# A cross-attention and mixture-of-experts block: the value bias moves from TensorE to VectorE, and three engines' programs are reordered

### What is the reference?

```python
# B=32 batches, S=112 queries, S2=375 keys, D=256; H=16 heads of 8, E=8 experts, top 2
hs = layernorm(x)
qp = relu(hs @ Wq + bias_q)
kp = relu(ctx @ Wk + bias_k)
vp = relu(ctx @ Wv + bias_v)                      # the value bias
logits = relu(qp @ kp.T) / sqrt(256) + mask
x = x + tanh(g0) * relu(logits @ vp)
hs = layernorm(x)
Q, K, V = hs @ q_w + q_b, hs @ k_w + k_b, hs @ v_w + v_b      # 16 heads
ao = softmax(Q K^T / sqrt(8)) @ V
mla_out = ao @ o_w + o_b
probs = softmax(mla_out @ router_w + router_b)    # top 2 of 8 experts
moe_out = combine(topk(probs), gelu(mla_out @ w1 + b1) @ w2 + b2)
x = x + tanh(g1) * (hs + 0.3 * moe_out)
```

### What does the change do?

The bias matmul goes away. VectorE adds the bias out of PSUM, and ScalarE applies relu in SBUF, later in its round. The copy of hsT moves from VectorE to ScalarE. In VectorE's round the first row maximum moves to the end of the round before, ahead of `hs`, the logits of the cross attention come ahead of the routing's first steps, and the places come after them; TensorE's matmuls for routing move behind the cross-attention scores. ScalarE's expert exponential moves behind the normalization. GpSimd computes `kx_lo` between the two scatters of a batch. TensorE's loop body holds eight batches; the other engines' holds two.

```diff
-        def pipeline(eng, iteration):
+        def pipeline(eng, iteration, step=2):
...
-            with eng.Fori(lo, hi - 1, 2) as i:
-                iteration(i, 0, lambda lag: True)
-                iteration(i + 1, 1, lambda lag: True)
+            with eng.Fori(lo, hi - step + 1, step) as i:
+                for k in range(step):
+                    iteration(i + k, k % 2, lambda lag: True)
...
@@ TensorE
-                    pe.wait_ge(s_vp_b, pos(i))
+                    pe.wait_ge(s_vb, pos(i))
...
-                    if d == 0:
-                        mm(o, one_r[:, 0:KP], bv_r[:], start=True, stop=False)
-                    mm(o, ctx_hi[:, u(0), d, c * KP:(c + 1) * KP], wv_hi[:, d, :], start=False, stop=False)
+                    mm(o, ctx_hi[:, u(0), d, c * KP:(c + 1) * KP], wv_hi[:, d, :], start=d == 0, stop=False)
...
@@ the block of routing matmuls (live(4): tri, one; live(3): rwf), now behind the scores into pm[1]
-                if live(3) or live(4):
-                    pe.wait_ge(s_vp_b, i + 1)
...
+                if live(3) or live(4):
+                    pe.wait_ge(s_vb, i + 1)
...
                     if live(0):
-                        pe.wait_ge(s_vp_a, i + 1)
+                        pe.wait_ge(s_va, i + 1)
...
-            pipeline(pe, iteration)
+            pipeline(pe, iteration, 8)
@@ ScalarE
+                if live(2):
+                    act.wait_ge(s_sub0, b(2) + 1)
+                    a(probs[:, 0:8, :], probs[:, 0:8, :], ACT.Exp, scale=float(KPH) ** -0.5).then_inc(s_exp0, 1)
                 if live(3):
                     act.wait_ge(s_aoT, b(3) + 1)
                     a(aoT[:, u(3), :], pm[1][:, 0:S], ACT.Copy).then_inc(s_aoT_sb, 1)
-                if live(2):
-                    act.wait_ge(s_sub0, b(2) + 1)
-                    a(probs[:, 0:8, :], probs[:, 0:8, :], ACT.Exp, scale=float(KPH) ** -0.5).then_inc(s_exp0, 1)
-                if live(0):
-                    act.wait_ge(s_vpa, i + 1)
-                    a(vp[:, u(0), 0:2, :].rearrange("p c n -> p (c n)"), pa[0:KP, 0, :], ACT.Relu).then_inc(s_vp_a, 1)
-                    act.wait_ge(s_vpb, i + 1)
-                    a(vp[:, u(0), 2, :], pa[0:KP, 1, 0:D], ACT.Relu).then_inc(s_vp_b, 1)
+                if live(1):
+                    act.wait_ge(s_hsT, b(1) + 1)
+                    a(hsT[:, u(1), :, :].rearrange("p c s -> p (c s)"), pm[0][:, 0:DC * S], ACT.Copy).then_inc(s_hsT_sb, 1)
...
-                if live(3):
-                    act.wait_ge(s_route, route(b(3), R_NMX))
-                    a(pe_[:, u(3), :], lg[:, u(3), :], ACT.Exp, bias=nmx[:, u(3), :], scale=1.0,
-                      accum_out=zs[:, u(3), :]).then_inc(s_pe, 1)
+                if live(0):
+                    act.wait_ge(s_va, i + 1)
+                    a(vp[:, u(0), 0:2, :], vp[:, u(0), 0:2, :], ACT.Relu).then_inc(s_vp_a, 1)
+                    act.wait_ge(s_vb, i + 1)
+                    a(vp[:, u(0), 2, :], vp[:, u(0), 2, :], ACT.Relu).then_inc(s_vp_b, 1)
...
+                if live(3):
+                    act.wait_ge(s_route, route(b(3), R_NMX))
+                    a(pe_[:, u(3), :], lg[:, u(3), :], ACT.Exp, bias=nmx[:, u(3), :], scale=1.0,
+                      accum_out=zs[:, u(3), :]).then_inc(s_pe, 1)
@@ VectorE
                 if live(2):
-                    largest(0)
                     dve.wait_ge(s_T0, pos(b(2)))
                     subtract(0, s_sub0)
-                if live(1):
-                    dve.wait_ge(s_hsT, b(1) + 1)
-                    v.tensor_copy(hsT[:, u(1), :, :].rearrange("p c s -> p (c s)"), pm[0][:, 0:DC * S]).then_inc(s_hsT_sb, 1)
                 if live(2):
-                    largest(1)
+                    largest(1, 2)
                     dve.wait_ge(s_T1, pos(b(2)))
                     subtract(1, s_sub1)
+                if live(0):
+                    dve.wait_ge(s_vpa, i + 1)
+                    v.tensor_tensor(vp[:, u(0), 0:2, :], pa[0:KP, 0, :].rearrange("p (c n) -> p c n", c=2),
+                                    bv[0:KP, :].unsqueeze(1).broadcast_to([KP, 2, D]), ALU.add).then_inc(s_va, 1)
+                    dve.wait_ge(s_vpb, i + 1)
+                    v.tensor_tensor(vp[:, u(0), 2, :], pa[0:KP, 1, 0:D], bv[0:KP, :], ALU.add).then_inc(s_vb, 1)
...
                 if live(2):
...
+                if live(1):
+                    largest(0, 1)
                 if live(0):
...
@@ GpSimd
-                    for k in range(2):
-                        g.indirect_dma_start(rows_d[:, :], bass.IndirectOffsetOnAxis(ap=slots[:, w, k:k + 1], axis=0),
-                                             row[:, w, k, :], None).then_inc(s_scat[w], 16)
+                    g.indirect_dma_start(rows_d[:, :], bass.IndirectOffsetOnAxis(ap=slots[:, w, 0:1], axis=0),
+                                         row[:, w, 0, :], None).then_inc(s_scat[w], 16)
...
+                if live(4):
+                    g.indirect_dma_start(rows_d[:, :], bass.IndirectOffsetOnAxis(ap=slots[:, w, 1:2], axis=0),
+                                         row[:, w, 1, :], None).then_inc(s_scat[w], 16)
```

More of the change, by code:

```diff
@@ L108, in flamingo_block @@
         bk = sb("bk", [128, DC])
-        bv_r = sb("bv_r", [128, D], F32R)
-        one_r = sb("one_r", [128, KP + 1], F32R)
+        bv = sb("bv", [128, D])
         maskT = sb("maskT", [KP, KC, S])
@@ L185, in flamingo_block @@
         fq_raw = free0[:, 0:DC * D].rearrange("p (c n) -> p c n", c=DC)
[L186 to L189, removed]
         wk = free0[:, 10 * D:12 * D].rearrange("p (c n) -> p c n", c=DC)
@@ L272, in flamingo_block @@
         s_setup = sem("s_setup")
-        s_bv = sem("s_bv")
         s_tanh = sem("s_tanh")
@@ L291, in flamingo_block @@
         s_vpb = sem("s_vpb")
+        s_va = sem("s_va")
+        s_vb = sem("s_vb")
         s_vp_a = sem("s_vp_a")
@@ L636, in value @@
                     o = pa[0:KP, c // 2, (c % 2) * D:(c % 2 + 1) * D]
-                    if d == 0:
-                        mm(o, one_r[:, 0:KP], bv_r[:], start=True, stop=False)
-                    mm(o, ctx_hi[:, u(0), d, c * KP:(c + 1) * KP], wv_hi[:, d, :], start=False, stop=False)
+                    mm(o, ctx_hi[:, u(0), d, c * KP:(c + 1) * KP], wv_hi[:, d, :], start=d == 0, stop=False)
                     mm(o, ctx_hi[:, u(0), d, c * KP:(c + 1) * KP], wv_lo[:, d, :], start=False, stop=False)
                     return mm(o, ctx_lo[:, u(0), d, c * KP:(c + 1) * KP], wv_hi[:, d, :], start=False, stop=d == DC - 1)
-                if static and i == 0:
-                    pe.wait_ge(s_bv, 4)
                 if live(0):
@@ L704, in iteration @@
                     last.then_inc(s_sc, 1)
+                if live(3) or live(4):
+                    pe.wait_ge(s_vb, i + 1)
+                if live(4):
+                    pe.wait_ge(s_route, route(b(4), R_OH))
+                    mm(pa[:, 1, P_EXP:P_EXP + E], tri[:, :], oh[:, u(4), :], start=True, stop=True)
+                    last = mm(pa[:, 1, P_EXP + E:P_EXP + 2 * E], one[:, :], oh[:, u(4), :], start=True, stop=True)
+                if live(3):
+                    pe.wait_ge(s_aoT_sb, b(3) + 1)
+                    last = mm(pa[0:S, 1, P_RT:P_RT + E], aoT[:, u(3), :], rwf[:, :], start=True, stop=True)
+                if live(3) or live(4):
+                    last.then_inc(s_rt, 1)
                 if live(1):
@@ L863, in _ @@
             last_aoT(X)
-            pe.wait_ge(s_vp_a, B)
+            pe.wait_ge(s_va, B)
             pe.wait_ge(s_avT_sb, X + 1)
@@ L874, in _ @@
             last.then_inc(s_qkv, 1)
-            pe.wait_ge(s_vp_b, B)
+            pe.wait_ge(s_vb, B)
             last_router(X)
@@ L969, in _ @@
             others = [
-                (gates[:], A["gates"], s_gates), (bk[:], A["bk"], s_gates), (bv, A["bv"].partition_broadcast(128), s_gates),
+                (gates[:], A["gates"], s_gates), (bk[:], A["bk"], s_gates), (bv[:], A["bv"].partition_broadcast(128), s_gates),
                 (wq[:], A["wq"].rearrange("(c p) n -> p c n", p=128), s_w), (bq[:], A["bq"], s_w),
@@ L1196, in rest_of_setup @@
             def rest_of_setup():
-                v.tensor_scalar(one_r[:], con[:, 0:KP + 1], 0.0, 1.0, ALU.mult, ALU.add)
                 dve.wait_ge(s_gates, 16 * 3)
[L1200 to L1206, removed]
                 dve.wait_ge(s_tanh, 1)
@@ L1227, in iteration, with largest @@
                 static = isinstance(i, int)
-                def largest(half_):
+                def largest(half_, lag):
                     g = slice(2 * half_, 2 * half_ + 2)
-                    dve.wait_ge(s_s, b(2) + 1)
-                    v.tensor_reduce(mx[:, u(2), 8 * half_:8 * half_ + 8],
+                    dve.wait_ge(s_s, b(lag) + 1)
+                    v.tensor_reduce(mx[:, u(lag), 8 * half_:8 * half_ + 8],
                                     sc4[0:S, g, 0:SH * S].rearrange("p g (j t) -> p g j t", j=SH),
@@ L1268, in iteration @@
                     split_weights()
```

(26 more changed lines are left out.)

### Where does the old version spend its time?

How to read it: one execution, slowest core, us unless ns; L and a number is a source line. 1 busy time by engine, 2 the same in 40 slices (tenths; PEclk the granted TensorE clock), 3 DMA queues, 4 the chain that set the end, 5 groups by cost and what they waited for, 6 DMA issues and landing times.

```text
span 712.6 us, 20127 instructions
## 1 busy us (share of the span) xinstructions
PE 651.0 (91%) x5705; PEld 583.5 (82%) x5706; DVE 483.4 (68%) x1621; ACT 411.4 (58%) x1029; POOL 379.3 (53%) x583
## 2 busy tenths in 40 slices
PE   1999999999999999999999999979799999999920
PEld 1899998899899989998998899844699999999820
DVE  4257888888888888888888888795243433333356
ACT  1367777777777777777777777634244444343300
POOL 2355767766676667676767676653133333333320
PEclk9999999999999999999999999999899999999975
DMA  6255611211121111111111110043544444444589
GB/s 189 97 197 176 241 37 43 63 35 38 38 63 35 38 42 58 35 41 44 53 35 41 46 51 14 15 91 58 171 162 160 163 158 166 154 157 158 183 239 330
DMA packets 57797, 73.25 MB, mean 103 GB/s; under 512 B 7845, under 2 KB 40483, under 8 KB 57635
## 3 DMA queue, kind: packets, MB, share of 16 engines
q1 hardware_dynamic: 40114, 46.41, 21.1%
q10 hardware_dynamic: 12576, 15.35, 6.5%
q0 software_dynamic: 5072, 11.08, 4.7%
HBM read 39.43 MB, written 17.78 MB: 80 GB/s over the span
## 4 chain that ended last, share of the span: by engine, by line
PE 89%; DMA 5%; issue 2%; ACT 1%; DVE 1%; ACTq 1%; POOL 1%; SPq 0%; POOLq 0%; DVEq 0%
PE sc L959 15%; PE pa L596 10%; PE pa L946 8%; PE sc L666 6%; PE pm L702 6%; PE pm L733 6%; PE pm L556 5%; PE pm L710 4%; PE pa L750 4%; PE sc L573 4%; PE pa L641 3%; PE pa L639 3%; PE pa L640 3%; DMA w<-y_d 3%; PE pm L712 2%; PE pa L638 2%
## 5 line engine op out<-in xcount | busy, mean ns | idle before, releaser
L1160 ACT ACTIVATE pT<-pa,b1T 128x128 f32<-128x128 f32 x252 | 72.1, 368 | 107.6 <-PE pa L946 107.5
L1730 POOL DMA_INDIRECT y_d<-vp,kpT x63 | 62.0, 983 | 125.2 <-DVE vp L1575 119.0
L959 PE MATMUL sc<-w,pT 128*128 x504 | 119.4, 380 | 0.7 <-ACT pT L1160 0.5
L959 PEld LDWEIGHTS sc<-w,pT 128*128 128x128 f32 x504 | 91.1, 191 | 11.0 <-issue 1.1
L1570 DVE TENSOR_TENSOR vp<-sc,b 128x256 f32<-128x256 f32 x63 | 26.8, 425 | 96.6 <-PE sc L959 96.6
L1666 POOL TENSOR_SCALAR kx_lo<-k_lo,con 128x112 fp32r<-128x112 f32 x124 | 68.5, 565 | 8.3 <-DVE k_lo L1319 7.2
L946 PEld LDWEIGHTS pa<-pT,w 128*128 128x128 f32 x504 | 67.6, 196 | 4.8 <-issue 1.7
L1657 POOL DMA_INDIRECT rows_d<-row,slots x56 | 55.5, 992 | 29.7 <-issue 24.8
L946 PE MATMUL pa<-pT,w 128*128 128x128 f32 x504 | 68.4, 280 | 1.0 <-DVE pT L1566 0.6
L1239 DVE TENSOR_TENSOR pT<-sc,mx 112x896 f32<-112x896 f32 x60 | 65.5, 1092 | 2.9
L1232 DVE TENSOR_REDUCE mx<-sc 112x8 f32<-112x896 f32 x60 | 64.9, 1082 | 0.5
(11 more groups left out here) (287 smaller groups left out, 1652.9 us busy)
## 6 DMA issues: line engine op xcount, KB each, us to landing
w<-w SPq DMA_DIRECT2D x59, 256.0 KB, 2.4
ctx_in<-in_ctx SPq DMA_DIRECT2D x32, 375.0 KB, 3.1
w<-in_w ACTq DMA_DIRECT2D x4, 2048.0 KB, 10.5
kpT<-rows_d SPq DMA_DIRECT2D x63, 65.0 KB, 1.9
xs<-in_x SPq DMA_DIRECT2D x32, 112.0 KB, 2.0
w<-y_d SPq DMA_DIRECT2D x16, 224.0 KB, 4.6
out<-xb ACTq DMA_DIRECT2D x16, 224.0 KB, 4.5
rows_d<-zrow SPq DMA_DIRECT2D x8, 260.0 KB, 4.7
```

The source lines that it names most:

```text
L959: last = mm(pt[:, v1, 0:D], hT[:, v1, f, :], w2[:, bass.ds(e, 1), f, :].rearrange("p o f -> p (o f)"), start=f == 0, stop=f == FC - 1)
L1160: last = a(hT[:, v, f, :], pa[:, v, f * TILE:(f + 1) * TILE], ACT.Gelu, bias=b1T[:, bass.ds(e, 1), f:f + 1].rearrange("p o f -> p (o f)"))
```

### How fast was the old version?

| what | value |
|---|---|
| time, median of 3 | 714.05 us |
| the profiled execution | 714.42 us, span of its core 712.6 us |
| TensorE busy, span | 651.0 us (91%) |
| TensorE busy, 240 to 310 us | 69.68 of 70 us |
| VectorE busy, 240 to 310 us | 59.22 of 70 us |
| ScalarE busy, 240 to 310 us | 51.68 of 70 us |
| GpSimd busy, 240 to 310 us | 48.49 of 70 us |
| VectorE's waits for q_hi, 130 to 424.8 us | 5.1 us in 21 waits |
| VectorE's waits for GpSimd's rstd, same stretch | 8.7 us in 21 waits |
| normalization on ScalarE, one (L1044) | 0.59 us |
| expert exponential on ScalarE, one (L1038) | 0.30 us, and 0.18 us for its accumulator |
| first stage | to about 440 us |

### What was predicted before the run?

TensorE set the pace before; VectorE and ScalarE were expected to become the limit. 714 us, plus 12 for longer rounds, less 3 for the end rounds, shorter setup and longer loop body, gave 723 us, range 704 to 731.

### Did it help?

Change in run time: +2.2%.

The changed kernel takes 728.38 us (median of 6 runs, 726.62 to 732.31), against 713.5 us: the ratio is 1.0217, with a 95% interval of 1.0189 to 1.0245. It is slower by 1.9 to 2.4%, and 728 lies in the predicted range of 704 to 731.

A forecast was written before the change was run, and what follows sets the result against it.

The forecast's parts named there:

- the longer body: TensorE's loop: with the shorter setup and the rounds at either end, said to give back 3 us.
- GpSimd's second scatter behind `kx_lo`: GpSimd's round: splitting the two scatters was said only to reorder an engine with slack; no cost was given.
- three bias matmuls fewer: TensorE, each batch: 0.35 us less, about 11 us over 32 batches, giving 703 us if TensorE stays the limit.
- VectorE and ScalarE become the limit: Batch stage: their round becomes 14.5 us against 14.04, TensorE waiting the difference; chance of slower 0.65.
- VectorE's round to 14.5 us: VectorE, once round in the new order: 10.4 us plus 4.1 us, against 14.04 us before.
- 12 us over 27 rounds: Batch stage: the longer round, 14.5 us against 14.04, adds 12 us over about 27 full rounds.
- the round before was taken as 14.04 us: Batch stage of the kernel before: 21 rounds in 294.8 us, the base the new round was compared with.
- from the second subtraction to the expert maximum: VectorE: bias additions, statistics, GpSimd's nmr, then ScalarE's normalization and expert exponential; 4.1 us against 2.75 before.
- From the expert maximum to the next second subtraction: VectorE: 11.38 us less the waits for q_hi and rstd and the hsT copy leaves 10.4 us.
- The bias itself: VectorE, behind the second subtraction: two bias additions of 768 elements, an estimated 0.94 us.
- The step that puts the expert exponential behind the normalization: ScalarE: normalization (0.59 us) now stands ahead of the expert exponential (0.30 and 0.18), which the expert maximum needs.

### Why was the prediction right, and where its account was wrong?

The prediction was 723 us, with 704 to 731 as its range. The time is 728.38 us. The direction and the range hold, but by luck: the largest terms of the sum do not.

**The main cause.** TensorE's loop body of eight batches costs 8 to 9 us of the 14.9 that the change loses. In the changed kernel with a body of two, nothing else altered, the time fell from 728.4 to 720.3 us; the kernel before with a body of eight alone rose from 714.2 to 723.4 us. At each of the two jumps back TensorE halts for 3.5 to 3.7 us while nothing that the profile shows holds it, and then runs at a lower granted clock: 0.54, mostly its 1.2 GHz level, in the 3.3 us behind the first halt, and 0.72 and 0.75 in the 3.4 and 3.0 us behind the second, where it is down to 0.50 for 2 us. Such a round takes 20 us instead of 14.1. The queue that loads instructions moved 27 packets between 110 and 400 us, against 1 in the kernel before and 2 in the changed kernel with a body of two, and exactly one packet in each halt; that TensorE waits for this fetch is inferred from it, and no run isolates it. The prediction took the longer body for a gain of a few tenths a round. That gain exists (rounds of 14.03 instead of 14.15 us in the kernel before, 2.5 us in all), but its two long rounds cost 11.7 us.

The Trainium skill, Runtime: NRT & Kernel Launch, section Instruction fetch mechanics, gives TensorE's instruction memory as 128 KiB or 2048 instructions, refilled in blocks of 16 KiB (256 instructions), and says that a taken branch whose target isn't in the current 2-page window has to fetch it before execution goes on. The trace agrees on the blocks (0.74 MB in 45 packets over the whole span are 16 KB each) and on a halt at the branch. An estimate by that page: 1,391 matmuls and loads in 70 us are about 280 a round, so 2,240 for eight rounds, more than 2048, and 560 for two. Those 560 are more than two blocks of 256, and yet the body of two moved only 1 or 2 packets in 290 us, so here the measurement fits the 2048 and not a window of two blocks. A body of four would fit by that estimate; it was not tried. By the same skill, TensorE: Matmul & The Clock Gate, section What's actually happening, an idle TensorE falls to 1.2 GHz; the granted clock of 0.54 behind the first halt agrees.

**The second cause.** The prediction said that GpSimd's second scatter behind `kx_lo` only reorders an engine with slack. That step was wrong, and it costs 4.9 us: with both scatters ahead of `kx_lo` again, and the body of two, the time fell from 720.3 to 715.5 us. GpSimd is busy 49 us of 70, but its order decides when the scatter goes out, and the copy of the next batch's rows waits for the landing. In one of the slow rounds after the change that copy started 3.9 us behind the scatter's start, 2.0 of them idle, and the chain from scatter to scatter took 14.40 us. The largest single piece in the traces is the first round of the loop: with a body of two it took 19.25 us with the scatters apart, 14.36 us together. In the changed kernel a scatter issued at 80.58 us, among the loads of the experts' biases, held the copy up until 87.31 us.

**Where TensorE's saving went.** The prediction said that three bias matmuls fewer free 0.35 us a batch, 11 us in all, if no other engine stands in the way. That was right: without any value bias the kernel before takes 703.8 us instead of 713.8. It also said that the saving is lost because VectorE and ScalarE become the limit. That it is lost holds; the way is not the predicted one. With the bias moved to VectorE, relu behind it in SBUF, and the rest of the order kept, the time is 737.6 us, 33.8 us more than without a bias: TensorE waits about 0.9 us in each round (18.1 us in 20 rounds) for VectorE to finish the bias, because its routing matmuls write the PSUM bank that VectorE reads. The rest of the reordering wins two thirds of that back: with it, the scatters together and a body of two the time is 715.5 us. Which of its steps does so was not isolated. These 715.5 us are still 11.6 us above the kernel without a bias. With the expert exponential first as well (713.5 us), the trace shows where the saving goes: a round takes 14.07 us against 13.80 without a bias, and all of the 0.27 us are lost where TensorE's weight loads wait for `kx_lo`, an operand of the softmax scores. GpSimd makes it behind the scatters, and these wait for slots that VectorE now computes late. No run moved the slots to test this. No kernel here kept the bias and came clearly below the 714 us of the kernel before.

**The term that was mis-sized.** The prediction summed VectorE's round to 14.5 us and took 12 us over 27 rounds from it. Outside of the long rounds the changed kernel's rounds are 14.10 us, 0.05 below those of before, and with a body of two and the scatters together the whole of the bias move and the reordering costs 1.3 us (715.5 against 714.2). A part of the 12 us was a misreading: the round before was taken as 14.04 us, from 21 waits in a stretch of 294.8 us, while the starts of the masked scores give 14.15 us, so that the same sum would have given 9 to 10 us. Its two parts: from the second subtraction to the expert maximum it gave 4.1 us, and the slow rounds have 4.3 to 5.1 us; but part of that is the wait for the layer norm's factor from GpSimd, which the late scatter causes. In the short rounds, of about 13.7 us, it takes 3.86 us, and with the scatters together it does so in the steady rounds. From the expert maximum to the next second subtraction it gave 10.4 us, and that took 9.87 us in the changed kernel. VectorE's wait for TensorE ahead of the places (0.31 us in each round before), which the prediction had left in, is no longer among its waits. The bias itself was sized well: 0.94 us given, 0.93 us from the start of the first addition to that of the next operation. The step that puts the expert exponential behind the normalization, on which the 4.1 us leaned, is worth 1 to 2 us: with the exponential first, the scatters together and a body of two, the kernel takes 713.5 us against 715.5 (means 714.0 and 715.1).

So the sum came near the time because two costs that it left out, 8 and 5 us, stood in for a 12 us cost of which 1.3 us was there. That the total fell into the range was luck.

**What stays open.** The last `lgT` starts 11.1 us later than before, and the span is 13.8 us longer. The other 2.7 us lie behind the first stage, and that part takes between 254 and 261 us in the traces of these eight kernels; they were not traced to a cause. Why the rounds of the changed kernel alternate between about 13.7 and 14.4 us was not isolated: in the short ones the copy of rows mostly starts about 3.1 us behind the scatter and in the long ones about 4.0 us.

### What carries over to other kernels?

A longer loop body can cost more in instruction fetches than it saves in jumps (here 11.7 us against 2.5): look for packets of the instruction queue inside the loop, and for one halt per pass put down to "issue" at the head of the body. An engine with idle time is not free to be reordered: ask when the last thing it sends off lands, and who waits for that landing. And when work leaves the engine that sets the pace, time the kernel with the work simply gone, then with it only moved; the first shows what the best order could gain, the second what the order as it stands costs.

### What did the runs show of the hardware that was not expected?

- The jump back to a body of eight rounds cost TensorE 3.4 to 4.0 us of halt, and the slower stretch behind it, at a granted clock of 0.50 to 0.75, 1.5 to 2.8 us more (a round of about 20 us against 14.0 to 14.1, less the halt). A jump back to a body of two cost about 0.25 us.
- Additions on VectorE out of PSUM took 0.68 us for 125x512 and 0.41 us for 125x256, and by the kernel's own semaphores TensorE could not write that bank meanwhile. With its routing matmuls ahead of the cross-attention scores it waited about 0.9 us a round for them, and with the matmuls behind the scores the tables of waits have no such wait.
- In the first stage of the changed kernel one and the same scatter took from 2.5 to 6.7 us from its start to the copy that waited for it, mostly 3.1 or 4.0 us; the 6.7 us was among loads that kept the DMA engines over 70% busy.
